# Causal prologue with work moved between engines, squares by halves, and filler transposes on TensorE

### What does this kernel compute?

```python
def _L0_ffn_ref(x, ...):           # two layers of:
    h = shift_token(x)
    q, k, v = split(h @ wqkv)      # 128 -> 3 * 512
    q, k = l2norm(q) * qs, l2norm(k) * ksc
    q, k = rotary_xpos(q, k)
    x = x + local_attention(q, k, v) @ wo
    h = layernorm(shift_token(x)) * lg + lb
    a, g = split(h @ w1 + b1)
    x = x + (a * gelu(g)) @ w2 + b2

def _L0_attn_ref(x, W_attn, b_attn, W_proj, b_proj):
    q, k, v = split(x @ W_attn + b_attn)     # 16 heads of 8
    q, k = rope(q), rope(k)
    attn = softmax(causal(q @ k.T / sqrt(8)))
    return (attn @ v) @ W_proj + b_proj

x = x + 0.5 * _L0_ffn_ref(_layernorm(x))
x = x + _L0_attn_ref(_layernorm(x))
x = x + 0.5 * _L0_ffn_ref(_layernorm(x))
```

### Which lines change?

- First feed-forward block: ACT squares each half (queries, keys) as soon as its matmul is done, two instructions of 512 columns in place of one of 1024; the casts of the identity and of the mask go from ACT, after its fourth tile, to GpSimd, ahead of its rotations.
- Causal prologue: ACT copies the values out without their bias, and the bias is added to the normalised output of each group on DVE; ACT also casts the high parts; the rotated tiles of all four groups have room of their own, and the sines go to idle tiles, so that DVE no longer waits between groups; DVE takes up its 48 maxima in one run, with three low parts among them; PE puts one turn behind every second maximum, in place of all turns after half of a quarter.
- Into the key steps: the table of the exponential is loaded ahead of the first exponential, and three more maxima of the second group stand before the first scores.
- Filler transposes of the identity into a free PSUM bank: 36, 8 and 14 in the last block's projection and first step, 5, 16 and 10 at its turn to the MLP, 6, 4 and 6 at that of the first block, 30 before the queries' turn in the prologue, 5, 5 and 4 at the end of the causal block.

```diff
@@ -57,7 +57,6 @@
 MROW = 24
-WARM = 14
@@ -65,6 +64,12 @@
+
+def keep_warm(nc, K, out, count):
+
+    for _ in range(count):
+        nc.tensor.transpose(out, K.ident[:, :], K.ident[:, :])
@@ -420,6 +425,10 @@
                 ln_apply(pool, nc.gpsimd, K, S, 1, LN_POOL, "ln_y_pool")
+                pool.wait_ge(S["ident_in"], 16)
+                pool.wait_ge(S["consts"], 48)
+                nc.gpsimd.tensor_copy(K.identb[:, :], K.ident[:, :]).then_inc(S["const_b"], 1)
+                nc.gpsimd.tensor_copy(mask[:, :, :], maskf[:, :, :]).then_inc(S["const_b"], 1)
             for l in range(DEPTH):
@@ -545,7 +554,7 @@
                     if which == 0:
-                        dve.wait_ge(S["squares"], TILE_BASE[L] + i + 1)
+                        dve.wait_ge(S["squares"], 2 * (TILE_BASE[L] + i + 1))
                     else:
@@ -845,10 +854,11 @@
                 def square(i):
-                    act.wait_ge(S["qkv"], TILE_BASE[L] + i + 1)
                     past(act, S["sumsq"], TILE_BASE[L] + i - 1)
-                    nc.scalar.activation(sq[i % 2], ps[:, qk_bank(i):qk_bank(i) + 2].rearrange("p b n -> p (b n)"),
-                                         ACT.Square).then_inc(S["squares"], 1)
+                    for z in range(2):
+                        act.wait_ge(S["qkv" if z else "q_mm"], TILE_BASE[L] + i + 1)
+                        nc.scalar.activation(sq[i % 2][:, z * INNER:(z + 1) * INNER], ps[:, qk_bank(i) + z],
+                                             ACT.Square).then_inc(S["squares"], 1)
@@ -878,11 +888,6 @@
                             out_y(i - 1)
-                        if l == 0 and i == NGR:
-                            act.wait_ge(S["ident_in"], 16)
-                            act.wait_ge(S["consts"], 48)
-                            nc.scalar.copy(K.identb[:, :], K.ident[:, :]).then_inc(S["const_b"], 1)
-                            nc.scalar.copy(mask[:, :, :], maskf[:, :, :]).then_inc(S["const_b"], 1)
                     else:
@@ -1022,6 +1027,8 @@
                                               wqkv[:, INNER * z:INNER * (z + 1)], start=True, stop=True)
+                        if which == 0 and z == 0:
+                            mm.then_inc(S["q_mm"], 1)
                     mm.then_inc(S["qkv"], 1)
@@ -1186,9 +1193,13 @@
                 if l == 0:
+                    if which == 1:
+                        keep_warm(nc, K, ps[:, 5, 0:P], 36)
                     turn(L, 0)
...
                     pe.wait_ge(S["y_mlp"], TILE_BASE[L])
+                if which == 1:
+                    keep_warm(nc, K, ps[:, 5, 0:P], 8)
                 pe.wait_ge(S["w_qkv"], 48 * (L + 1))
@@ -1209,6 +1220,9 @@
                     step(i)
+                    if which == 1 and i == 0:
+                        pe.wait_ge(S["v_out"], TILE_BASE[L] + 2)
+                        keep_warm(nc, K, ps[:, 7, 0:P], 14)
@@ -1244,15 +1258,21 @@
                     output(N - 1)
+                    keep_warm(nc, K, ps[:, 5, 0:P], 5)
                     exchange(0)
+                    keep_warm(nc, K, ps[:, 5, 0:P], 16)
                     pe.wait_ge(S["w_mlp"], 208 * (L + 1))
...
                     turn_first()
+                    keep_warm(nc, K, ps[:, 5, 0:P], 10)
                 else:
+                    keep_warm(nc, K, ps[:, 5, 0:P], 6)
                     turn_h(0)
...
                     turn_first()
+                    keep_warm(nc, K, ps[:, 5, 0:P], 4)
                     output(N - 1)
+                    keep_warm(nc, K, ps[:, 5, 0:P], 6)
                     exchange(1)
@@ -1307,6 +1327,9 @@
+EARLY = 3
+
@@ -1314,7 +1337,7 @@
                 for m in range(1, NG) if MAX_BASE[m + 1] > done]
-        new = done + max(rate, default=0)
+        new = done + max(rate, default=0) + (EARLY if s == 0 else 0)
         job = None
@@ -1336,7 +1359,8 @@
 FIRST_TURN = [4 + 5 * k for k in range(NT // 4)]
-HIGH_BEFORE = {FIRST_TURN[0]: (0,), FIRST_TURN[0] + 2: (1,), FIRST_TURN[1]: (2,), FIRST_TURN[2]: (3,)}
+HIGH_BEFORE = {FIRST_TURN[0] + 2: (1,), FIRST_TURN[1]: (2,), FIRST_TURN[1] + 2: (3,)}
+LOW_AFTER = {3: 1, 8: 2, 14: 3}
 Q0 = [0] + [C] * (NT // 4 - 1)
@@ -1373,8 +1397,18 @@
         spare = pr[:, :, :, :].rearrange("p s h t -> p (s h t)")
-        raw = spare[:, 0:2048].rearrange("p (s i n) -> p s i n", s=2, i=4)
-        cb = spare[:, 2048:3072].rearrange("p (i n) -> p i n", i=4)
+
+        def rotated(room, k):
+
+            a = 0 if k == 0 else 2 * C * 4 + 4 * C * (k - 1)
+            return room[:, a:a + 4 * (2 * C - Q0[k])].rearrange("p (i n) -> p i n", i=4)
+
+        def sine_room(k):
+
+            if k == 3:
+                return spare[:, 2560:3072].rearrange("p (i n) -> p i n", i=4)
+            tiles = K.y[:, (0, 12, 8)[k]:(8, 16, 12)[k]].rearrange("p i c -> p (i c)")
+            return tiles.rearrange("p (i n) -> p i n", i=4)
         yT2 = sb("yT2", [P, 512])
@@ -1422,7 +1456,7 @@
                 pool.wait_ge(S["c_sin"], 2 * (k + 1))
-                qk = raw[:, k % 2, :, Q0[k]:2 * C].rearrange("p i (m d) -> p i m d", d=4)
+                qk = rotated(spare, k).rearrange("p i (m d) -> p i m d", d=4)
                 nc.gpsimd.tensor_tensor(
@@ -1442,50 +1476,41 @@
-                g = GO[k]
                 dve.wait_ge(S["c_qkv"], k + 1)
-                past(dve, S["c_lo"], k if k >= 2 else 0)
                 b = 3 * (k % 2)
                 nc.vector.tensor_tensor(
-                    raw[:, k % 2, :, Q0[k]:], ps[:, b:b + 2].rearrange("p b (i n) -> p (b i) n", n=2 * C)[:, :, Q0[k]:],
+                    rotated(spare, k), ps[:, b:b + 2].rearrange("p b (i n) -> p (b i) n", n=2 * C)[:, :, Q0[k]:],
                     batt[:, Q0[k]:2 * C].rearrange("p (o n) -> p o n", o=1).broadcast_to((P, 4, 2 * C - Q0[k])),
                     ALU.add).then_inc(S["c_biased"], 1)
-                bv = batt[:, 2 * C:].rearrange("p (o h d) -> p o h d", o=1, d=D2)
-                nc.vector.tensor_tensor(
-                    vv[:, 4 * g:4 * g + 4, :, 0:D2], slots(ps[:, b + 2].rearrange("p (i n) -> p i n", n=C)),
-                    bv.broadcast_to((P, 4, H2, D2)), ALU.add).then_inc(S["c_v"], 1)
...
                 dve.wait_ge(S["c_biased"], k + 1)
-                past(dve, S["c_rot"], k)
+                dve.wait_ge(S["c_tp"], 3 + k // 2)
                 for a in range(2):
-                    halves = raw[:, k % 2, :, Q0[k]:2 * C].rearrange("p i (h a d) -> p i h a d", a=2, d=4)
+                    halves = rotated(spare, k).rearrange("p i (h a d) -> p i h a d", a=2, d=4)
                     nc.vector.tensor_tensor(
-                        cb[:, :, Q0[k]:].rearrange("p i (h a d) -> p i h a d", a=2, d=4)[:, :, :, a],
+                        sine_room(k).rearrange("p i (h a d) -> p i h a d", a=2, d=4)[:, :, :, a],
                         halves[:, :, :, 1 - a],
...
-            def parts(k):
+            def add_parts(k):
+
+                dve.wait_ge(S["c_cos"], k + 1)
+                dve.wait_ge(S["c_sin"], 2 * (k + 1))
+                nc.vector.tensor_tensor(rotated(spare, k), rotated(spare, k), sine_room(k),
+                                        ALU.add).then_inc(S["c_rot"], 1)
+
+            def low_parts(k):
                 g = GO[k]
-                dve.wait_ge(S["c_cos"], k + 1)
-                qk = raw[:, k % 2, :, Q0[k]:2 * C]
-                dve.wait_ge(S["c_sin"], 2 * (k + 1))
-                nc.vector.tensor_tensor(qk, qk, cb[:, :, Q0[k]:], ALU.add).then_inc(S["c_rot"], 1)
-                dve.wait_ge(S["c_rot"], k + 1)
-                if k:
-
-                    dve.wait_ge(S["c_ks"], 2 * k)
-                    dve.wait_ge(S["c_qs"], 2)
-                nc.vector.tensor_copy(hi[:, :, Q0[k]:], qk).then_inc(S["c_hi"], 1)
                 dve.wait_ge(S["c_hi"], k + 1)
...
                     if z or k == 0:
-                        nc.vector.tensor_tensor(out, slots(raw[:, k % 2, :, z * C:(z + 1) * C]),
+                        nc.vector.tensor_tensor(out, slots(rotated(spare, k)[:, :, z * C - Q0[k]:(z + 1) * C - Q0[k]]),
                                                 slots(hi[:, :, z * C:(z + 1) * C].bitcast(F32)),
@@ -1527,7 +1552,13 @@
                     rsum[:, :, :].rearrange("p j (h o) -> p j h o", o=1).broadcast_to((P, OWN, HG, D2)),
-                    ALU.mult).then_inc(S["c_o"], 1)
+                    ALU.mult).then_inc(S["c_on"], 1)
+
+                dve.wait_ge(S["c_on"], n + 1)
+                part = o[:, :, 32 * g:32 * (g + 1)]
+                nc.vector.tensor_tensor(
+                    part, part, batt[:, 2 * C + 32 * g:2 * C + 32 * (g + 1)].rearrange("p (o n) -> p o n", o=1)
+                    .broadcast_to((P, OWN, 32)), ALU.add).then_inc(S["c_o"], 1)
@@ -1551,19 +1582,22 @@
             sine(0)
+            biased(1)
+            sine(1)
             nc.vector.tensor_copy(cmask[:, :, :], cmf[:, :, :]).then_inc(S["c_bias"], 1)
-            for k in range(1, 4):
-                biased(k)
-                if k == 3:
```

(90 more changed lines are left out.)

### Where does the old version spend its time?

One profiled execution on the slowest core, in us unless ns is written; L12 is line 12 of the kernel. 1 busy time (PEld: TensorE's weight loads), 2 busy tenths in 40 slices (PEclk: granted clock), 3 DMA queues, 4 the chain that ended last, 5 costly groups with the idle time before them and its releaser, 6 DMA issues. The chain is left out here.

```text
span 763.8 us, 15179 instructions; the slowest of 8 cores (753.4 to 763.8 us)
## 1 busy us (share of the span) xinstructions
PE 665.6 (87%) x5543; PEld 437.5 (57%) x5543; DVE 497.1 (65%) x1112; ACT 477.7 (63%) x1253; POOL 195.0 (26%) x142
## 2 busy tenths in 40 slices
PE   4898899989989889999897685999999996786785
PEld 1335688875543468888565554555555543374373
DVE  4787998564468888865567897687777402632633
ACT  2867789973467778998432354556566783663662
POOL 1696654000529344310000330000000001710700
PEclk9999999997999999999798888899999996896897
DMA  6502233350010123332001400000000000121210
GB/s 163 158 1 65 75 85 104 93 184 14 1 29 0 29 83 85 102 95 57 1 1 38 125 0 1 1 1 1 2 1 1 1 1 0 56 88 26 58 30 11
DMA packets 27306, 35.69 MB, mean 47 GB/s; under 512 B 8456, under 2 KB 15840, under 8 KB 26592
## 3 DMA queue, kind: packets, MB, share of 16 engines
q1 hardware_dynamic: 27232, 34.71, 16.0%
HBM read 14.58 MB, written 0.20 MB: 19 GB/s over the span
## 5 line engine op out<-in xcount | busy, mean ns | idle before, releaser
L1537 DVE TENSOR_REDUCE c_mparts<-c_ps 128x1 f32<-128x512 f32 (+2 forms) x192 | 118.8, 654 | 37.4 <-PE c_ps L1725 21.9
L1631 ACT ACTIVATE c_pr<-c_ps 128x768 f32<-128x768 f32 (+2 forms) x128 | 93.4, 770 | 55.6 <-PE c_ps L1740 47.5
L922 ACT ACTIVATE sS<-ps,mx 128x128 f32<-128x128 f32 x304 | 106.7, 377 | 32.9 <-DVE mx L600 32.8
L476 POOL TENSOR_TENSOR ta<-qk,rc 128x1024 f32<-128x1024 f32 x32 | 75.5, 2359 | 99.3 <-DVE tb L343 79.5
L600 DVE TENSOR_REDUCE mx<-ps 128x4 f32<-128x512 f32 x76 | 48.9, 685 | 66.0 <-PE ps L1083 66.0
L1725 PE MATMUL c_ps<-c_kT,c_qmT 128*128 128x512 f32 (+2 forms) x192 | 82.9, 463 | 5.8 <-DVE c_vv L1454 3.8
L1023 PE MATMUL ps<-wqkv,sS 128*128 128x512 f32 x152 | 78.5, 647 | 7.6 <-DVE qk L588 3.5
L1740 PE MATMUL c_ps<-c_qT,c_kT 128*128 128x384 f32 (+2 forms) x256 | 70.3, 360 | 2.7 <-ACT c_qT L1621 1.9
L922 ACT ACTIVATION_READ_ACCUMULATOR sS<-ps,mx 128x1 f32 x304 | 65.8, 216 | 0.0
L1725 PEld LDWEIGHTS c_ps<-c_kT,c_qmT 128*128 128x128 f32 x192 | 38.3, 204 | 44.2 <-DVE c_mparts L1537 36.7
L1101 PE MATMUL ps<-ident,sS 128*128 128x128 f32 x304 | 50.2, 290 | 13.5 <-ACT sS L922 9.3
(11 more groups left out here) (191 smaller groups left out, 1437.7 us busy)
## 6 DMA issues: line engine op xcount, KB each, us to landing
vs<-v SPq DMA_DIRECT2D x38, 256.0 KB, 2.3
ve<-v SPq DMA_DIRECT2D x76, 128.0 KB, 2.4
wqkv<-in_wqkv SPq DMA_DIRECT2D x4, 768.0 KB, 4.3
rc<-in_rope_cc SPq DMA_DIRECT2D x2, 1024.0 KB, 8.9
rs<-in_rope_s SPq DMA_DIRECT2D x2, 1024.0 KB, 12.2
w<-in_w SPq DMA_DIRECT2D x4, 341.0 KB
x_tok<-in_x SPq DMA_DIRECT2D x4, 256.0 KB, 6.9
ta<-in_local_mask SPq DMA_DIRECT2D x1, 1024.0 KB, 5.6
```

The costliest lines, as they stand in the source:

```text
L476: nc.gpsimd.tensor_tensor(by_head(ta[:, i % 2]), by_head(qk[:, i]), rc[:, i].rearrange("p z a d -> p z (a d)").rearrange("p z (o d) -> p z ...
L922: nc.scalar.activation(prob[:, p, s, :], ps[:, 2 + z, j * P:(j + 1) * P], ACT.Exp, bias=mx[:, p, s:s + 1], accum_out=rsum[:, p, s:s + 1]). ...
L1537: nc.vector.tensor_reduce(mparts[:, n % 2, HG * j + h, part:part + 1], ps[:, max_bank(unit), 0:width], AX_X, ALU.max).then_inc(S["c_max"], 1)
L1631: nc.scalar.activation(pr[:, step % 2, 2 * pair:2 * pair + 2, off:], ps[:, 2 * (unit % 2):2 * (unit % 2) + 2, off:QW], ACT.Exp, scale=floa ...
```

### How long did it take before?

| what | us |
|---|---|
| median of 3 runs | 766.15 (763.62 to 768.48) |
| the profiled execution's own time | 765.59 |
| its span on the slowest core (core 6) | 763.8 |
| spans of the 8 cores | 753.4 to 763.8 |
| busy PE, DVE, ACT, POOL on core 6 | 665.6, 497.1, 477.7, 195.0 |
| first feed-forward block / causal block / last feed-forward block | about 0 to 414 / 414 to 641 / 641 to 764 |
| causal prologue (first DVE work to the last maximum of the first group) | 413.9 to 474.1 |

### What happened to the run time?

Run time went down by 3.6%.

The changed kernel takes 736.27 us (median of 4 runs, 734.21 to 742.43) against 764.88 us before, measured beside it: a ratio of 0.9636, 95% interval 0.9565 to 0.9708, or 28.6 us less. The profiled execution took 734.21 us.

What follows compares the result with a forecast made beforehand. The prediction held that no single engine bounds the kernel. Prologue, key steps, mask cast, squares, fillers and added costs summed as 766 - 7 - 2 - 2 - 3 - 8 + 2 = 746 us, range 735 to 757.

Steps and rivals of the forecast that it cites:

- The term of the fillers: Last block and first block's MLP turns: filler transposes raise TensorE's granted clock, 8 us less in all.
- the step on the prologue: Causal prologue: the first group's 48 maxima take 31 to 32 us and start about 1 us earlier, about 7 us less.
- The 36 fillers ahead of the last projection: Last block, first projection: they probably delay it by about as much as the faster clock returns from its 7.79 us.
- The 2 us set aside for overhanging fillers and the added bias operations: Cost across the kernel: additional bias operations and fillers outlasting their waits add about 2 us.
- Squares by halves: First block: squares start half a tile earlier and close most of DVE's 0.62 us wait every second tile, 3 us less.
- The mask cast: First block: the 1.89 us cast leaves ACT, where it held up tiles, for idle GpSimd, about 2 us less.
- The key steps: On the way to the first exponential: table load moves into idle time, three early maxima fill the wait, 2 us together.
- The strongest way to the other side: Fillers run at low clock and overhang at every stage, PE and ACT handing over turns hold the prologue: about 769 us.

### Why was the prediction right, and which of its terms were off?

The forecast was 746 us with a range of 735 to 757; the measured 736.27 us lies near its lower end. The direction and the main mechanisms were right. The forecast gain was 20 us and the measured one 28.6; one term, that of the fillers, was 9 us too small and accounts for the gap, and half of the step on the prologue missed.

**The main cause of the gain is the granted clock of TensorE, held up by the filler transposes.** Fillers are transposes of the identity whose result nobody reads, put where TensorE would wait. With all added fillers taken out the kernel took 752.95 us, a ratio of 0.9851 against 0.9636: 16.4 of the 28.6 us. By the average over the eight traced cores (758.0 us before, 745.2 without fillers, 731.2 with them) it is 14.0 of 26.8 us. On the slowest cores, before against after, the stages with fillers lost 17.4 us: 3.6 and 3.4 in the first block's MLP stages, 0.7 at the end of the causal block, 5.3 and 4.4 in the two layers of the last block. In these two layers the clock was 0.82 and 0.83 without fillers and 1.00 with them, while DVE, ACT and GpSimd did the same work in the same busy time. Matmuls of one column in the same places did not do it: in f32 they filled PE's records to 59.00 of 64.40 us and the clock was 0.81; in bf16, where 16 of them are over in 0.54 us, they left the layers at 56.5 and 50.4 us, where full transposes give 52.6 and 46.8. With the fillers alone added to the kernel before, the last block's layers took the same 52.6 and 46.8 us as in the full change. The Trainium skill, "TensorE: Matmul & The Clock Gate", section "The HAM clock gate", has the array at 1.2 GHz after idling and at 2.4 GHz after sustained work. Core 6 of the kernel before agrees: its granted clock was 0.50 from 638 to 650 us, among the waits around the last block's first norm, and 1.00 from 230 to 250 us, where PE was busy for 18.90 of 20 us. The same page of the Trainium skill, section "PE-mode transpose", says that the full clock does not engage for transposes. Here it did: on core 0 of the changed kernel PE ran nothing but the 36 f32 transposes from 616.47 to 622.1 us, the granted clock was 0.52 up to 620.0 us and 0.99 from there to 622.3 us, and the measurement decides.

**The term of the fillers was mis-sized: 8 us forecast, 17 measured.** The forecast reckoned from the largest matmuls. It put 2.5 us on each of the last block's two MLPs, and this was right for the 12 records it looked at (6.95 to 4.49 us). It stopped there. Each layer also had its projection at a half clock (7.79 and 7.08 us of records, now 5.39 both) and its local attention (15.7 us between the first and last row maxima, now 14.0). The two layers of the last block lost 5.3 and 4.4 us, not 2.5 each. And the forecast gave the first block's two turns to the MLP 2 us together, where on the slowest core the low clock ran on through a series of small matmuls and the first eight of 512 columns, 6.07 us in layer 1 and now 3.68: 7.0 us in all on this core. A core that had no low stretch there had nothing to gain: one of the kernel without fillers took 52.8 and 52.5 us in these stages, as with them. A stage's mean clock tells this at once. The last block ran at 0.82 to 0.84 for 112 us, so it spent 32 to 36% of it, some 38 us, at half clock. If all of that were work of TensorE, half of it, 19 us, could come back (an estimate of the upper bound); 9.7 us did, and the forecast had priced 6.5.

**The 36 fillers ahead of the last projection were judged rightly.** They delayed the turn by 1.9 us (it starts 3.8 us after the norm's statistics in place of 1.9) and gave back 2.4 us in the projection behind it; the stage went from 10.3 to 10.0 us. The 2 us set aside for overhanging fillers and the added bias operations did not show: the 36 fillers overhang by the 1.9 us just named, and the shorter projection pays for it.

**The prologue: 7 us forecast, 5.6 measured.** The 48 maxima take 31.4 us in place of 37.5, as forecast (31 to 32 us). The spread of PE's turns among them is needed for it: with the turns bunched again and all moved work kept, they took 38.2 us, and DVE waited 8.0 us for PE in place of 2.5. That spreading alone, without the moved work, would do it was not run. And the forecast read the 2.50 us in front of one dozen as a wait for the turns only. On core 6 the granted clock was 0.50 from 459.7 to 462.7 us, within this wait, and 0.83 over all the maxima; the four cores where it was 0.93 took 35.1 or 35.2 us before. So some 2.4 of the 6.1 us on the slowest core are the clock again, which is 0.94 now. The fillers have no part in it: without them the maxima took 31.3 to 31.7 us. The other half of the step missed. It said that the maxima would start 1 us earlier because values and high casts leave DVE; they start 0.5 us later, 23.3 us into the block in place of 22.8. The low parts of the first group, which the first turns wait for, now stand behind DVE's work on the second group's rotation (PE waited 4.97 us for them, where it had waited 2.82 us for ACT's copies), and DVE's small operations got slower beside GpSimd's (below).

**Squares by halves: 3 us forecast, 4.5 measured.** With whole squares the projection stages took 45.0 and 46.8 us in place of 42.8 and 44.5. DVE's wait at every second tile is 0.50 us with whole squares and 0.19 us with halves. The forecast's 16 waits of 0.62 us are 9.9 us, of which it kept 3 after a cost of ACT's second instruction that it read from no row. The halves close about 0.3 us at each wait, and layer 1 had 0.50 us there before too.

**The mask cast: 2 us forecast, 2.1 measured**, as the rest of layer 0's projection, which layer 1 does not have; the wait behind the cast fell from 2.62 to 0.50 us with whole squares. **The key steps: 2 us forecast, 1.2 measured** on the slowest cores, 3.4 by the middle of the eight (44.2 to 40.8 us): the table load moved into idle time, but the first scores still waited for the copies of the queries (2.00 us on ACT). No run took the table load or the early maxima out.

**The strongest way to the other side**, fillers that overhang because they run at the low clock, cost nothing with transposes. On seven of the eight cores the 36 ran at full clock (4.12 us, 0.11 us each); on core 0 the clock fell to half as they began, they took 5.79 us, and yet this core ended among the earliest (730.2 us). It happened in the experiment with f32 fillers of one column, at twice the instructions and at half clock, 15.49 us in one place, and that kernel took 791.99 us.

### What carries over to other kernels?

Where the granted clock of a stage is below 1.00, price the whole stage, not its largest matmuls: ask what each group in it would take at full clock, small ones too, and try fillers in every wait on the way into it, few enough to end about when the wait does. Take fillers whose cost has been read from a record (0.11 us for a 128x128 f32 transpose here), since a variant that looks smaller can be longer and leave the clock low, as the one-column matmuls did here. Where one engine feeds another through a few buffers, try to spread the side work among the main items: here the moved work gave nothing in the maxima without the spread (38.2 us against 37.5 before), and with it 31.4 us.

### What did the runs show that was not expected?

- The fillers drew the cores together: in the traces, spans of 730.2 to 732.4 us with them, 738.3 to 754.3 us without, 753.4 to 763.8 us before (the three other runs with fillers spread over 3.6, 5.6 and 12.6 us, the last with two cores at a clock of 0.95). The metric is the slowest core, so this counts: the MLP stage of layer 1 before took 55.8 us on core 6 and 52.4 us on core 2, and 52.4 or 52.5 us on all eight cores after.
- A one-column f32 matmul is two instructions (88 for 44 fillers in the causal block, 348 for 174 in the feed-forward blocks), where the 128-column f32 transposes are one instruction each. At full clock the instructions of both are 0.11 us apart (28 in 3.19 us, 36 in 4.12 us), so a one-column filler costs twice a transpose; at a granted clock of 0.50 the 72 took 15.49 us, 0.21 us apart.
- DVE operations were longer while GpSimd multiplied in the same stretch. The timeline of DVE and of GpSimd, kernel after, core 5:

```profile
410.74 1.96 DVE L1493 TENSOR_TENSOR y_tok<-c_pr,c_r2s 128x256 f32<-128x256 f32 x2
...
414.83 0.75 DVE L1493 TENSOR_TENSOR y_tok<-c_pr,c_r2s 128x256 f32<-128x256 f32 x2
...
410.18 1.90 POOL L1460 TENSOR_TENSOR c_pr<-c_pr,c_r2c 128x1024 f32<-128x1024 f32 x1 [1.07 <-DVE y_tok L1493]
```

  The same two operations take 1.96 us beside GpSimd's product and 0.75 us clear of it, and the subtraction at 416.10 us takes 1.53 us beside another and 0.69 us alone. This is read from the trace only; no run took GpSimd's product away.
